# Weights summed and transformed in another order, one transfer for two half images, and later averages in a Winograd convolution with group norm

## What was changed

The weights come in one layout only (input channels on partitions). VectorE sums their absolute values over the taps, and TensorE sums that over the input channels, where ScalarE summed rows of the other layout. The planes of the weights are made two points at a time: stage 0 before the first transforms, stages 1 and 2 between and behind them, each with its own count of `weights_ready`. Some factors of 2 move from the planes to the sums of the rows. ScalarE takes sum and squares of each first unit in turn. Loads and stores of unit R are one transfer each. `average(0)` moves from before unit B of stage 2 in step 1 to before unit B of stage 0 in step 2, and `centre` from the start of step 2 to behind the copy of unit B.

```diff
@@ -203,20 +201,19 @@
         STACK_INC = 4 * 16
-        UNIT_INC = [16, 16, 32]
+        UNIT_INC = [16, 16, 16]
         STEP_PRODUCTS = 3 * STAGES
...
+        def u_parts(c, stage):
             high_, low_ = (ua[:, 0], ua[:, 1]) if c == 0 else (ur[:], low_rest)
...
+            slots = slice(2 * stage, 2 * stage + 2)
+            planes, f = ((u[c][:, slots], 1.0 / 6) if stage < 2 else
+                         (wc[c][:, 0:3:2].rearrange("p i k o -> p i (k o)"), 0.25))
+            return (high_[:, slots].rearrange("p s k o -> p s (k o)"),
+                    low_[:, slots].rearrange("p s k o -> p s (k o)"), planes, f)
@@ -230,10 +227,9 @@
                 else:
-                    for i in (0, 1):
-                        sp.dma_start(xt[i * REST:(i + 1) * REST, par, R, 1:H + 1],
-                                     x[bass.ds(first + i, 1), P:CH].rearrange("n c h w -> (n c) h w"))\
-                          .then_inc(x_loaded[par][R], 16)
+                    sp.dma_start(xt[:, par, R, 1:H + 1].rearrange("p h w -> p (h w)"),
+                                 x[first:first + 2, P:CH].rearrange("n c h w -> n c (h w)"))\
+                      .then_inc(x_loaded[par][R], 16)
@@ -242,9 +238,8 @@
                 else:
-                    for i in (0, 1):
-                        sp.dma_start(out[bass.ds(first + i, 1), P:CH, rows].rearrange("n c h w -> (n c) h w"),
-                                     xt[i * REST:(i + 1) * REST, par, t, held]).then_inc(y_stored[par][t], 16)
+                    sp.dma_start(out[first:first + 2, P:CH, rows].rearrange("n c h w -> n c (h w)"),
+                                 xt[:, par, t, held].rearrange("p h w -> p (h w)")).then_inc(y_stored[par][t], 16)
@@ -260,15 +255,12 @@
-            sp.dma_start(wr[0], w_rows[0:P]).then_inc(rows_loaded, 16)
+            sp.dma_start(wc[0], w_cols[0:P]).then_inc(cols_loaded[0], 16)
             for i in (0, 1):
-                sp.dma_start(wr[1][i * REST:(i + 1) * REST], w_rows[P:CH]).then_inc(rows_loaded, 16)
+                sp.dma_start(wc[1][i * REST:(i + 1) * REST], w_cols[P:CH]).then_inc(cols_loaded[1], 16)
             sp.dma_start(ident[:], identity).then_inc(ident_loaded, 16)
-            sp.dma_start(wc[0], w_cols[0:P]).then_inc(cols_loaded[0], 16)
             for t in (A, B, R):
                 load(0, 0, t)
-            for i in (0, 1):
-                sp.dma_start(wc[1][i * REST:(i + 1) * REST], w_cols[P:CH]).then_inc(cols_loaded[1], 16)
             sp.dma_start(mats[:], matrices).then_inc(const_loaded, 16)
@@ -291,18 +283,14 @@
                             stack((j + 1) % STEPS, (j + 1) % 2)
...
-                                    sp.wait_ge(y_stored[1 - par][t], STEPS * UNIT_INC[t] * (m + par) + CREDIT)
...
+                        if not (first and (par, j) == (0, 0)):
+                            for t in (A, B, R):
+                                sp.wait_ge(finished[t], k)
+                                store(image - (2 if j == 0 else 0), par if j else 1 - par, t, (j - 1) % STEPS)
+                        if j == 0 and not final:
+                            for t in (A, B, R):
+                                sp.wait_ge(y_stored[1 - par][t], STEPS * UNIT_INC[t] * (m + par) + CREDIT)
+                                load(image + 2, 1 - par, t)
@@ -355,16 +343,21 @@
             pe.wait_ge(cleared, 1)
+            pe.wait_ge(columns_ready, 2)
+            for at, col, couts in ((slice(0, P), 0, slice(0, P)), (slice(0, REST), 1, slice(P, CH)),
+                                   (slice(REST, P), 1, slice(P, CH))):
+                nc.tensor.matmul(ps[at, 0, col:col + 1], column[:, 0, couts], ones[:, 0:1], start=True, stop=False)
+                nc.tensor.matmul(ps[at, 0, col:col + 1], column[0:REST, 1, couts], ones[0:REST, 0:1],
+                                 start=False, stop=True).then_inc(weights_summed, 1)
             pe.wait_ge(diag_ready, 1)
             pe.wait_ge(const_loaded, 64)
-            pe.wait_ge(summed, 7)
+            pe.wait_ge(summed, 9)
             average(0)
             average(1)
-            pe.wait_ge(weights_ready, 1)
@@ -374,12 +367,14 @@
                                 pe.wait_ge(stacked[j % 2][t], STACK_INC * (2 * n + j // 2 + 1))
-                            if (j, stage, t) == (1, 2, B) and not last:
+                            if (j, stage, t) == (2, 0, B) and not last:
                                 pe.wait_ge(summed, SUMS * (n + 1) + 7)
                                 average(1)
+                            if k == 0 and t == A:
+                                pe.wait_ge(weights_ready, stage + 1)
                             pe.wait_ge(copied[t], STAGES * k + stage + 1)
@@ -481,25 +476,19 @@
             nc.scalar.activation(sd[:, 0:1], ones[:, 0:1], ACT.Sqrt)
-            act.wait_ge(rows_loaded, 48)
-            for c in (0, 1):
-                nc.scalar.activation(wr[c], wr[c], ACT.Abs, accum_out=scales[:, 0, c:c + 1]).then_inc(weights_summed, 1)
             sum_x(0, 0, A, 0, 0)
-            sum_x(0, 0, B, 0, 2)
-            sum_x(0, 0, R, 0, 4)
+            sum_squares(0, 0, A, 2)
+            sum_x(0, 0, B, 0, 3)
+            sum_squares(0, 0, B, 5)
+            sum_x(0, 0, R, 0, 6)
             split_means(0)
-            for t in (A, B, R):
-                sum_squares(0, 0, t, 7 + t)
+            sum_squares(0, 0, R, 9)
             centre(0, 0)
             split_spreads(0)
-            act.wait_ge(planes_ready, 1)
-            for high_, _, planes, f in u_parts(1):
-                nc.scalar.mul(high_, planes, f).then_inc(weights_high, 1)
             deviation(0)
                 high(0, t, 0, 0)
-            act.wait_ge(weights_ready, 1)
@@ -510,8 +499,6 @@
                         stats = j if not final else None
-                        if stats == 2:
-                            centre(p, p_par)
                         if ahead:
@@ -524,6 +511,8 @@
                         copy_stage(0, k, B, j)
+                        if stats == 2:
+                            centre(p, p_par)
                         copy_stage(0, k, R, j)
@@ -648,10 +637,10 @@
                 to = part[:, t % 2, 0:n]
-                nc.vector.tensor_tensor(to[:, :, 0], plus0, plus2, ALU.add)
-                nc.vector.scalar_tensor_tensor(to[:, :, 1], minus2, 2.0, minus1, ALU.mult, ALU.add)
-                nc.vector.scalar_tensor_tensor(to[:, :, 2], plus2, 4.0, plus1, ALU.mult, ALU.add)
-                nc.vector.scalar_tensor_tensor(to[:, :, 3], minus5, 8.0, minus1, ALU.mult, ALU.add)\
+                nc.vector.scalar_tensor_tensor(to[:, :, 0], plus2, 0.5, plus0, ALU.mult, ALU.add)
+                nc.vector.tensor_tensor(to[:, :, 1], minus2, minus1, ALU.add)
+                nc.vector.scalar_tensor_tensor(to[:, :, 2], plus2, 2.0, plus1, ALU.mult, ALU.add)
+                nc.vector.scalar_tensor_tensor(to[:, :, 3], minus5, 4.0, minus1, ALU.mult, ALU.add)\
                   .then_inc(rowed[t], 1)
@@ -678,16 +667,20 @@
-            dve.wait_ge(weights_summed, 2)
-            link(nc.vector.tensor_scalar(scales[:, 1], scales[:, 0], LEAST, None, ALU.max))
-
-            link(nc.vector.tensor_scalar(scales[:, 2].bitcast(I32), scales[:, 1].bitcast(I32), EXPONENT, None,
+            for c in (0, 1):
+                dve.wait_ge(cols_loaded[c], 16 * (c + 1))
+                nc.vector.tensor_reduce(column[:, c], wc[c].rearrange("p i k o -> p o (i k)"), AX.X, ALU.add,
+                                        apply_absolute_value=True).then_inc(columns_ready, 1)
+            dve.wait_ge(weights_summed, 3)
+            link(nc.vector.tensor_scalar(scales[:, 0], ps[:, 0, 0:2], LEAST, None, ALU.max))
+
+            link(nc.vector.tensor_scalar(scales[:, 1].bitcast(I32), scales[:, 0].bitcast(I32), EXPONENT, None,
-            link(nc.vector.tensor_scalar(unscale[:], scales[:, 2], 1.0 / (U_SCALE * V_SCALE), None, ALU.mult))
-            link(nc.vector.reciprocal(scales[:, 3], unscale[:]))
+            link(nc.vector.tensor_scalar(unscale[:], scales[:, 1], 1.0 / (U_SCALE * V_SCALE), None, ALU.mult))
+            link(nc.vector.reciprocal(scales[:, 2], unscale[:]))
-                link(nc.vector.tensor_scalar(diag[:, c], ident[:], scales[:, 3, c:c + 1], 1.0 / V_SCALE,
+                link(nc.vector.tensor_scalar(diag[:, c], ident[:], scales[:, 2, c:c + 1], 1.0 / V_SCALE,
@@ -697,47 +690,47 @@
...
+            def planes(c, stage):
...
+                plus1, plus2, minus1, minus2 = (u[c][:, s] for s in range(4))
+                if stage == 0:
+                    nc.vector.scalar_tensor_tensor(plus1, g0, -1.0, g2, ALU.mult, ALU.subtract)
+                    link(nc.vector.scalar_tensor_tensor(plus2, g2, 2.0, g1, ALU.mult, ALU.add))
+                    nc.vector.tensor_tensor(plus1, plus1, g1, ALU.subtract)
+                    link(nc.vector.scalar_tensor_tensor(plus2, g0, 0.5, plus2, ALU.mult, ALU.add))
+                else:
```

(71 more changed lines are left out.)

## The program it belongs to

```python
# x: (32, 192, 56, 56) float32; weight: (192, 192*9); bias: (192,)
def _gn(v, G=32, eps=1e-5):
    g = v.reshape(B_, G, C_ // G, H_, W_)
    m = jnp.mean(g, axis=(2, 3, 4), keepdims=True)
    s = jnp.var(g, axis=(2, 3, 4), keepdims=True)
    return ((g - m) / jnp.sqrt(s + eps)).reshape(v.shape)

x = x + conv3x3(_gn(x), weight, padding=1) + bias    # 192 to 192 channels, stride 1
```

## Baseline

| what | value |
|---|---|
| median of 3 runs | 1578.83 us |
| the profiled execution's own time | 1575.52 us |
| its span in the trace | 1573.7 us |
| TensorE busy | 1486.1 us (94%) |
| VectorE busy | 1359.0 us (86%) |
| ScalarE busy | 909.0 us (58%) |
| granted TensorE clock, mean | 0.992 |
| first product of the body | 66.56 us |

### Its profile

How to read it: one execution, slowest core, us unless ns; L and a number is a source line. 1 busy time by engine, 2 the same in 40 slices (tenths; PEclk the granted TensorE clock), 3 DMA queues, 4 the chain that set the end, 5 groups by cost and what they waited for, 6 DMA issues and landing times.

```text
span 1573.7 us, 49900 instructions
## 1 busy us (share of the span) xinstructions
PE 1486.1 (94%) x21764; PEld 1402.7 (89%) x21764; DVE 1359.0 (86%) x2796; ACT 909.0 (58%) x1370; POOL 0.2 (0%) x4
## 2 busy tenths in 40 slices
PE   0399999999999999999999999999999999999998
PEld 0299999899998989999998999999989999999997
DVE  5688989989897988989988798988979988898995
ACT  5375574746647466574845648475574846647342
POOL 0000000000000000000000000000000000000000
PEclk9999999999999999999999999999999999999999
DMA  7184655647366373655637266374645738365432
GB/s 221 37 223 101 194 137 148 190 111 224 95 194 168 89 233 95 196 140 145 197 108 223 81 206 170 94 229 117 188 127 165 192 93 249 78 202 152 125 98 94
DMA packets 78218, 241.05 MB, mean 153 GB/s; under 512 B 13744, under 2 KB 13872, under 8 KB 71856
## 3 DMA queue, kind: packets, MB, share of 16 engines
q1 hardware_dynamic: 78000, 237.87, 53.7%
HBM read 80.94 MB, written 77.07 MB: 100 GB/s over the span
## 4 chain that ended last, share of the span: by engine, by line
PE 50%; DVE 20%; DMA 17%; SPq 5%; ACT 4%; issue 3%; DVEq 0%; ACTq 0%
PE ps L352 48%; DMA out<-xt 9%; DMA xt<-x 8%; DVE va L628 3%; DVE xt L662 3%; DVE diff L589 2%; ACT unread L398 2%; PE ps L324 2%; DVE vr L628 2%; DVE v L615 2%; DVE rest L636 1%; DVE v L618 1%; DVE part L651 1%; ACT va L467 1%; DVE part L652 1%
## 5 line engine op out<-in xcount | busy, mean ns | idle before, releaser
L352 PE MATMUL ps<-va,ua 128*128 128x224 f16 (+3 forms) x13824 | 1100.0, 250 | 24.5 <-DVE va L628 22.1
L352 PEld LDWEIGHTS ps<-va,ua 128*128 128x128 f16 (+1 forms) x13824 | 887.4, 103 | 94.9 <-issue 57.0
L479 ACT ACTIVATE prod<-ps,unscale 128x448 f32<-128x448 f32 (+1 forms) x576 | 331.8, 584 | 504.6 <-PE ps L352 503.3
L352 PE MATMUL ps<-st,ur 128*128 128x224 f16 (+3 forms) x4608 | 489.5, 249 | 0.0
L628 DVE SCALAR_TENSOR_TENSOR va<-v,rstd,va 128x1008 f16<-128x1008 f32 (+1 forms) x128 | 184.7, 1443 | 165.1 <-ACT va L467 165.0
L352 PEld LDWEIGHTS ps<-st,ur 128*128 128x128 f16 (+1 forms) x4608 | 314.3, 103 | 2.8
L352 PE MATMUL ps<-st,ul 128*128 128x224 f16 (+3 forms) x1536 | 286.6, 248 | 1.1 <-issue 1.1
L352 PE MATMUL ps<-st,us 128*128 128x224 f16 (+3 forms) x1536 | 287.1, 248 | 0.0
L662 DVE SCALAR_TENSOR_TENSOR xt<-part,biases,xt 128x896 f32<-128x896 f32 (+1 forms) x192 | 197.2, 1027 | 0.1
L467 ACT ACTIVATE va<-v,rstd 128x1008 f16<-128x1008 f32 (+1 forms) x128 | 162.9, 1273 | 45.1 <-DVE v L620 45.1
L589 DVE TENSOR_TENSOR diff<-xt 128x896 f32<-128x896 f32 (+1 forms) x192 | 185.7, 967 | 0.7 <-DVE ul L738 0.7
(11 more groups left out here) (66 smaller groups left out, 564.4 us busy)
## 6 DMA issues: line engine op xcount, KB each, us to landing
xt<-x SPq DMA_DIRECT2D x32, 1568.0 KB, 8.5
st<-vr SPq DMA_DIRECT2D x192, 174.0 KB, 4.0
out<-xt SPq DMA_DIRECT2D x64, 448.0 KB, 5.8
xt<-x SPq DMA_DIRECT2D x32, 784.0 KB, 9.4
st<-vr SPq DMA_DIRECT2D x192, 130.5 KB, 2.4
out<-xt SPq DMA_DIRECT2D x64, 336.0 KB, 3.2
out<-xt SPq DMA_DIRECT2D x64, 224.0 KB, 3.4
st<-vr SPq DMA_DIRECT2D x64, 173.9 KB, 4.3
```

Source lines behind the costliest of these rows:

```text
L352: mm = nc.tensor.matmul(ps[at, CHAINS * t + chain, 0:n * W], lhs, tile_of(i, which, kx), start=(stage == 0 and i_term == 0), stop=(i_term ...
L479: nc.scalar.mul(prod[:, t, stage, :, 0:n], ps[:, CHAINS * t:CHAINS * (t + 1), 0:n], unscale[:, c:c + 1])\
```

## On the chip

Change in run time: +27.5%.

The changed kernel takes 2018.91 us (median of 4 runs, 2016.96 to 2020.18) against 1583.34 us of the kernel before in the same comparison: 1.2746 times as long, 95% interval 1.2684 to 1.2807. It is slower by some 435 us.

The account below looks back on a forecast made before the run. TensorE was taken to bound the kernel, with its start and its waits deciding. From 1578.8 us: 15 off for the start, 14 for the averages, 0.5 for single transfers, 1 added for later loads: about 1550 us, range 1541 to 1563.

Parts of the forecast that it names:

- the other terms of the sum: Whole kernel, besides the single transfers: 15 us off the start, 14 us off TensorE's body waits, 1 us added for later loads.
- The step that failed: Rest channels' loads and stores: single transfers save issues on a queue that doesn't bound, under 1 us, 0.5 in the sum.
- The 1 us taken back for later loads of A and B: Loads of A and B: now following the store of R, they may land a little later, adding 1 us.
- The strongest way to the other side: Second average: later loads, averages and centring make spreads late; TensorE waits 3.1 us in 15 pairs, 46 us, about 1596.
- a chance of 0.03 for slower: Whole kernel: chance given to a kernel slower by over 1%; faster by over 1% had 0.87, within 1% 0.1.
- The start: Weight preparation before the first product: staged weights bring that product at about 51.5 us instead of 66.56, 15 us earlier.
- the two reductions of the weights over the taps: Start: two reductions of some 1.9 us replace two ScalarE passes, so scaling again starts near 17.3 us.
- The added work: Between transforms and first product: two lows of 1.3 and the inverse deviation, 0.8 us, fill some waits for ScalarE.
- The averages: Body: split means averaged three product units, some 8.6 us, apart; nearly all TensorE's 15.1 us of waits go, 14 us saved.

## Looking back

### Why the prediction was wrong

Predicted were 1550 us and a faster kernel; measured were 2018.91 us. The main cause is the single transfer of the rest channels (unit R). Its source has an outermost dimension of 2, and the trace shows it on two of sixteen DMA engines: while it is alone the DMA share is 0.13 at 53 GB/s, and two packets are under way. A load of 1568 KB takes 40.65 us in one pair (before, each half of it had a median of 9.4 us to landing), ScalarE waits 486.8 us in all for `x`, and TensorE stands 403.0 us because ScalarE's copies come late. With loads and stores back in two transfers and everything else of the change kept, the kernel took 1545.37 us, inside the predicted 1541 to 1563 us: the other terms of the sum held together.

**The step that failed** is "The single transfers of the rest channels save issues on a queue that doesn't bound, under 1 us at the end". It priced two transfers against one by the time to issue them (about 0.57 us each) and took for granted that the transfer itself would run as the two had. It cost 474 us: with the loads alone put back into two transfers the kernel took 1648.7 us, so 370 us go with them and the last 103 us with the stores. The kernel before with nothing but the single load took 2002.81 us, against 1592.82 us without it. That the shape and not the single transfer does it, a single load over 16 images instead of two shows: with an outermost dimension of 16 the kernel before took 1602.76 us. The 1 us taken back for later loads of A and B (the 128 other channels of each image), which queue behind the store of R, named the right neighbour and missed the thing itself.

**The strongest way to the other side**, waits of 3.1 us at the average of the spreads for about 1596 us, did not come: with the transfers of unit R put back, and all later loads, averages and centring kept, the products behind 75 us wait 1.5 us in 7 for the spreads, 0.2 us at most. The slowdown came by a path that the prediction didn't name at all, and a chance of 0.03 for slower was far too small for a kernel in which ScalarE already waited 58.3 us for `x`.

**The start** was right in mechanism and 1 us off, once the transfers were put back: the first product at 52.58 us where 51.5 was predicted, 14.0 us earlier than before. One size in it was off: the two reductions of the weights over the taps took 3.05 us each, where some 1.9 were taken. Scaling began at 19.03 us instead of 17.3 and the transforms at 38.69 instead of 37.4; from there to the first product it was 13.9 us, where 14.1 were taken. The added work did fill the waits for ScalarE, as was said:

```profile
49.25 1.35 DVE L718 SCALAR_TENSOR_TENSOR st<-xt,ur 128x1152 f16<-128x1152 f32 x1
49.37 1.42 ACT L465 ACTIVATE va<-v,rstd 128x1344 f16<-128x1344 f32 x1 [5.11 <-DVE v L612]
50.90 1.62 DVE L620 SCALAR_TENSOR_TENSOR va<-v,rstd,va 128x1344 f16<-128x1344 f32 x1 [0.30 <-ACT va L465]
...
52.58 1.86 PE L343 MATMUL ps<-va,ua 128*128 128x224 f16 x9 [14.82 <-DVE va L620]
```

This is the kernel with the transfers put back. The low part of the weights (1.35 us) fills nearly all of ScalarE's 1.42 us, and 0.30 us of waiting are left. In the changed kernel the same step came 18 us later, at 70.54 us, because the first R landed only at 47.4 us.

**The averages** were right: the waits for the split means in the body, 15.1 us before, are gone. In the kernel with the transfers put back, the span behind the first product shrank from 1507.1 to 1491.5 us (1573.7 - 66.56; 1544.1 - 52.58), 15.6 us, where 14 were taken for the averages; in the body from 366.5 to 1500 us TensorE is busy 1128.19 of 1133.50 us. 14.0 and 15.6 are the 29.6 us between the two spans. Which share of the 15.6 the averages alone bring was not measured alone.

**The clock** wasn't in the sum. The mean granted clock is 0.885 against 0.992 before. It falls to 0.50 while TensorE stands and is 0.66 on the mean from 1124 to 1130 us, right behind one such wait of 25 us. TensorE is busy 1535.3 us, where the kernel with the transfers put back needs 1480.4 us for the same products, so the waits cost some 55 us on top of their own length (an estimate from these two figures). With 395 us more waits for copies (403.0 - 8.0) and the later first product (18.0 us) this gives 468 of the 472 us between the two spans.

### What to carry to other kernels

Before two transfers are joined into one, look at the outermost dimension that the joined one has: joined over two images it was 2, and 2 engines of 16 moved it, which made a load of 1568 KB last 40.65 us. Count the rate, not the issues. In a trace the sign is a DMA share that stands at a few sixteenths (0.13, two of them, here) while everybody waits for that transfer; and a change of shape must be looked up in the built program, since dimensions that lie next to each other in memory are merged again.

When a bundle of changes misses, put back its cheapest-looking part first: here the joined loads and stores of one unit, priced at under 1 us, hid a kernel that is 2.8% faster than before (1545.37 us, with the other changes kept).

### What the runs showed of the hardware

- Transfers on few DMA engines went with slower others: with the stores of unit R alone as single transfers (two of their packets under way at once), loads of A and B over all engines had a median of 16.2 us to landing instead of 10.5.
- Four DMA engines carried a load at 1.3 times the rate of two, not twice: a packet of 12544 B took 0.73 us on the mean with four under way and 0.474 us with two, and one load 29.47 us against 35.93.
- VectorE's sum of absolute values over 9 taps, read 192 elements apart, took 3.05 us for 1728 elements a partition; a multiplication of two float32 tensors of 1728 elements a partition took 1.96 us.
- Waiting costs TensorE twice: its clock was at 0.50 while it stood some 25 us and at 0.66 in the window behind it, 55 us more busy time for the same products.
